# A decoder layer with a mixture of experts: gate weights spread by DMA through HBM instead of by a matmul, expert sums two blocks behind, and another order of work at both ends of cross attention and at the end of the kernel

### What does this kernel compute?

```python
x = _layernorm(x + attn(x))                  # self attention, relative positions
# cross attention, M = 77
dots = jnp.einsum('bhnd,bhmd->bhnm', q, k) * SCALE
attn = jax.nn.softmax(dots, axis=-1)
out = jnp.einsum('bhnm,bhmd->bhnd', attn, v)
x = _layernorm(x + out @ wo.T + bo)
# mixture of experts
gate_probs = jax.nn.softmax(x @ Wg + bg, axis=-1)
_, top_idx = jax.lax.top_k(gate_probs, 2)
selected = gate_probs * one_hot(top_idx).sum(-2)
selected = selected / (selected.sum(-1, keepdims=True) + 1e-08)
h = jax.nn.gelu(jnp.einsum('bsf,efh->bseh', x, W1) + b1)
expert_out = jnp.einsum('bseh,ehf->bsef', h, W2) + b2
x = _layernorm(x + jnp.einsum('bsef,bse->bsf', expert_out, selected))
```

### What was edited?

- The picking matrix and its matmul in each of the 32 steps go, and VectorE's copy out of PSUM with it. The gate's rows, transposed into four bands of one PSUM bank and copied once, are written to HBM and read back for each expert as one transfer that spreads 2,048 values over 128 partitions. The input for the picking matrix is no longer loaded.
- VectorE weights and sums a block two steps behind, not one, over four PSUM banks instead of two.
- After the last units of cross attention the work goes batch by batch and interleaved, the logits too, and the first two chunks of the first expert's first product come before the last logits. TensorE no longer waits for the gate's first step before it.
- Transposing the gate's result takes one PSUM bank and one copy, and the next product no longer waits for that copy. The gate has 25 steps.
- In front of cross attention's loop the first two scores come before the last batch's queries, and their maximum, subtraction and exponential between those queries' stacks.
- At the end of the kernel ScalarE scales 8 of the 16 final tiles, and the last sum comes before the statistics of the third batch.

```diff
-                queries_high(12, 13, 14, 15)
...
+                queries_high(12)
+                exp(0, 0)
+                queries_high(13, 14)
+                exp(0, 1)
+                queries_high(15)
...
+                def at2_T(b):
                     act.wait_ge(s["at2T_ps"], b + 1)
                     act.activation(wide[:, b, :], psum[:, b, :], ACT.Copy).then_inc(s["at2T"], 1)
-                for b in range(B):
-                    if b % 2 == 0:
-                        part = slice(b * T, b * T + 2 * T)
-                        act.wait_ge(s["mv2"], part.stop)
-                        act.activation(rstd[:, part], mv[:, part, 1], ACT.Sqrt,
-                                       bias=epsc[:, 0:1]).then_inc(s["sq2"], 1)
+
+                def root2(b):
+                    part = slice(b * T, b * T + T)
+                    act.wait_ge(s["mv2"], part.stop)
+                    act.activation(rstd[:, part], mv[:, part, 1], ACT.Sqrt, bias=epsc[:, 0:1]).then_inc(s["sq2"], 1)
+
+                def x2_T(b):
                     act.wait_ge(s["x2T_ps"], b + 1)
                     act.activation(x2T[:, S * b:S * b + S], psum[:, 4 + b, :], ACT.Copy).then_inc(s["x2T"], 1)
                     act.activation(x2Th[:, S * b:S * b + S], psum[:, 4 + b, :], ACT.Copy).then_inc(s["x2T_high"], 1)
+
+                finish(B - 1, CU)
+                at2_T(0)
+                finish(B - 1, CU + 1)
+                at2_T(1)
+                at2_T(2)
+                finish(B - 1, CU + 2)
+                finish(B - 1, CU + 3)
+                root2(0)
+                at2_T(3)
+                root2(1)
+                x2_T(0)
+                root2(2)
+                x2_T(1)
+                root2(3)
+                x2_T(2)
+                x2_T(3)
...
+                query_stacks(10, 11)
+                shift(0, 0)
+                query_stacks(12)
+                shift(0, 1)
+                query_stacks(13, 14, 15)
 
...
+                def sums2(b):
+                    residual_and_stats((b,), s["y2_ps"], s["res2"], s["st2"], ready=s["x1bo"])
+                    means(range(T * b, T * b + T), s["st2"], s["mv2"])
+
+                def hat2(b):
+                    normalise(range(T * b, T * b + T), x2, s["sq2"], s["rstd2"], s["x2"], b + 1)
+
+                def low2(b):
                     v.wait_ge(s["x2T_high"], b + 1)
                     v.tensor_tensor(x2Tl[:, S * b:S * b + S], x2T[:, S * b:S * b + S],
                                     x2Th[:, S * b:S * b + S].bitcast(F32), ALU.subtract).then_inc(s["x2T_low"], 1)
+
+                for u in range(CU, CU + 3):
+                    finish(B - 1, u)
+                sums2(0)
+                for u in range(CU + 3, CU + CLEAD):
+                    finish(B - 1, u)
+                sums2(1)
+                hat2(0)
+                sums2(2)
+                hat2(1)
+                sums2(3)
+                low2(0)
+                hat2(2)
+                hat2(3)
+                low2(1)
+                low2(2)
+                low2(3)
...
+                pe.wait_ge(s["k_band"], 4)
+                pe.wait_ge(s["v2"], B)
+                scores(0, 0)
+                pe.wait_ge(s["x1T"], B)
+                scores(0, 1)
                 queries(3)
...
+                def logits(b):
+                    if b == 0:
+                        pe.wait_ge(s["x2T_high"], 1)
+                        pe.wait_ge(w.consts_in, 16 * 4)
+                    pe.wait_ge(s["x2T"], b + 1)
+                    for i in range(T * b, T * b + T):
+                        last = pe.matmul(psum[:, 4, i * E:(i + 1) * E], x2T[:, i * P:(i + 1) * P], w.wg[:],
                                          start=True, stop=True)
-                last.then_inc(w.logits, 1)
+                    if b == B - 1:
+                        last.then_inc(w.logits, 1)
+
+                def first_hidden(ch):
+                    if ch == 0:
+                        pe.wait_ge(w.split_done, 1)
+                        pe.wait_ge(s["res2"], B)
+                        pe.wait_ge(s["x2T_low"], 1)
+                    parts = (w.w1h, w.w1l), (x2Th, x2Tl)
+                    for a, x in PASSES:
+                        last = pe.matmul(psum[:, ch, :], parts[0][a][:, 0, ch * P:(ch + 1) * P], parts[1][x][:, 0:S],
+                                         start=(a, x) == PASSES[0], stop=(a, x) == PASSES[-1])
+                    last.then_inc(w.hidden_ps, 1)
+
+                finish(B - 1, CU)
+                pe.wait_ge(s["sub"], B * CU)
+                turn_at2(0)
+                finish(B - 1, CU + 1)
+                turn_at2(1)
+                turn_at2(2)
+                cross_out(0)
+                finish(B - 1, CU + 2)
+                cross_out(1)
+                cross_out(2)
+                finish(B - 1, CU + 3)
+                finish(B - 1, CU + 4)
+                turn_at2(3)
+                cross_out(3)
+                turn_x2(0)
+                turn_x2(1)
+                logits(0)
+                logits(1)
+                turn_x2(2)
+                first_hidden(0)
+                logits(2)
+                turn_x2(3)
+                first_hidden(1)
+                logits(3)
...
-        pool.tensor_copy(self.pickw[:, par, :], self.pick[:, bass.ds(e, 1), :].rearrange("p a j -> p (a j)")
-                         ).then_inc(self.picked, 1)
+        pool.wait_ge(self.consts_in, 16 * 4)
...
-        selS = sb("selS", [P, B * S], F32R)
+        selS = sb("selS", [P, S])
+        gate_rows = nc.dram_tensor("gate_rows", (E, B, S), F32).ap()
         accT = x2T[:].rearrange("p (b i) -> p b i", b=B)
         part = sb("part", [P, 2, S])
-        share = sb("share", [P, 2, S])
+        share = sb("share", [P, 2, B * S])
...
+                def bring_share(e, par):
+                    sp.dma_start(share[:, par, :], gate_rows[bass.ds(e, 1)].rearrange("e b i -> e (b i)")
+                                 .to_broadcast([P, B * S])).then_inc(share_in[par], 16)
+
+                sp.wait_ge(s["selS"], 1)
+                for b in range(B):
+                    sp.dma_start(gate_rows[:, b, :], selS[BAND * b:BAND * b + E, :]).then_inc(s["gate_rows"], 16)
+                sp.wait_ge(s["gate_rows"], 16 * B)
+                bring_share(0, 0)
+                bring_share(1, 1)
...
+                        sp.wait_ge(s["weighted"], B * (2 * p + par - 1))
+                        bring_share(2 * p + par, par)
...
+                def scaled(i):
+                    act.activation(fin[:, i, :], psum[:, i // QB, i % QB * P:(i % QB + 1) * P], ACT.Identity,
+                                   bias=shiftc[:, i:i + 1], scale=rstd[:, i:i + 1]).then_inc(s["final_act"], 1)
...
-                    b = k % B
+                    b, par = k % B, k // B
                     v.wait_ge(s["out_ps"], STEPS * p + k + 1)
-                    v.wait_ge(s["share"], STEPS * p + k + 1)
-                    v.scalar_tensor_tensor(part[:, k % 2, :], psum[:, bankY + k % 2, :],
-                                           w.b2[:, bass.ds(2 * p + k // B, 1)], share[:, k % 2, :],
+                    if b == 0:
+                        v.wait_ge(share_in[par], 16 * (p + 1))
+                        v.wait_ge(w.shifts, 2 * p + par + 1)
+                    v.scalar_tensor_tensor(part[:, k % 2, :], psum[:, bankY + k % YS, :],
+                                           w.b2e[:, par:par + 1], share[:, par, S * b:S * b + S],
                                            ALU.add, ALU.mult).then_inc(s["weighted"], 1)
                     v.wait_ge(s["weighted"], STEPS * p + k + 1)
                     v.tensor_tensor(accT[:, b, :], accT[:, b, :], part[:, k % 2, :], ALU.add).then_inc(s["acc"], 1)
 
-                def bring(p, k):
-                    v.wait_ge(s["share_ps"], STEPS * p + k + 1)
-                    v.tensor_copy(share[:, k % 2, :], weight[:, k % 2, :]).then_inc(s["share"], 1)
-
                 def slot(p, k):
                     low(p, k)
-                    if k:
-                        bring(p, k - 1)
-                        add(p, k - 1)
+                    if k >= 2:
+                        add(p, k - 2)
                     elif not first(p):
-                        bring(p - 1, STEPS - 1)
-                        add(p - 1, STEPS - 1)
+                        add(p - 1, STEPS + k - 2)
...
-                            pe.wait_ge(w.picked, 2 * p + par + 1)
-                        pe.matmul(weight[:, k % 2, :], w.pickw[:, par, :], selS[:, b * S:(b + 1) * S],
-                                  start=True, stop=True).then_inc(s["share_ps"], 1)
+                        if first(p) and bankY + k == SEL_BANK:
+                            pe.wait_ge(s["selS"], 1)
+                        if k >= YS or not first(p):
+                            pe.wait_ge(s["weighted"], STEPS * p + k - YS + 1)
                     pe.wait_ge(s["gelu_low"], n + 1)
                     parts = (w.w2h, w.w2l), (hh, hl)
```

(74 more changed lines are left out.)

119 lines of the change are left out of this document (44 added, 75 removed).

### What did one profiled run look like?

How to read it: one execution, slowest core, us unless ns; L and a number is a source line. 1 busy time by engine, 2 the same in 40 slices (tenths; PEclk the granted TensorE clock), 3 DMA queues, 4 the chain that set the end, 5 groups by cost and what they waited for, 6 DMA issues and landing times. The chain is left out here.

```text
span 744.0 us, 16532 instructions
## 1 busy us (share of the span) xinstructions
PE 684.4 (92%) x5708; PEld 507.0 (68%) x5708; DVE 592.3 (80%) x1471; ACT 567.5 (76%) x868; POOL 346.8 (47%) x357
## 2 busy tenths in 40 slices
PE   4889999999999999999988879999689999999993
PEld 1456666666766667666766537888668888888882
DVE  4678788887887888888886778885778888888877
ACT  3667887787878878788754669997388888888881
POOL 4447776677766777667888012215002112221100
PEclk8599999999999999999999999999599999999997
DMA  3899999999999999999970200000001110000001
GB/s 124 333 386 373 392 397 400 395 402 371 380 378 380 382 372 376 383 380 371 384 302 3 86 0 2 1 0 2 0 1 30 28 29 0 28 28 28 1 1 56
DMA packets 33362, 148.56 MB, mean 200 GB/s; under 512 B 5851, under 2 KB 12303, under 8 KB 16911
## 3 DMA queue, kind: packets, MB, share of 16 engines
q1 hardware_dynamic: 32431, 146.63, 51.7%
q10 hardware_dynamic: 864, 1.05, 0.4%
HBM read 75.18 MB, written 72.49 MB: 198 GB/s over the span
## 5 line engine op out<-in xcount | busy, mean ns | idle before, releaser
L299 POOL TENSOR_SCALAR neg<-neg,nmax 128x512 f32<-128x512 f32 x128 | 214.4, 1675 | 94.5 <-DVE nmax L463 91.5
L463 DVE CUSTOM_DVE_ANT_0 neg<-psum,bd 128x512 f32<-128x512 f32 x256 | 175.4, 688 | 62.2 <-PE psum L615 60.5
L362 ACT ACTIVATE staged<-psum 128x1024 f32<-128x1024 f32 x121 | 124.4, 1028 | 54.1 <-PE psum L601 49.8
L369 ACT ACTIVATE probT<-psum 128x512 f32<-128x512 f32 x256 | 150.3, 596 | 17.3 <-PE psum L623 15.0
L623 PE MATMUL psum<-ident,neg 128*128 128x128 f32 x1024 | 153.9, 273 | 3.1 <-POOL neg L299 1.8
L623 PEld LDWEIGHTS psum<-ident,neg 128*128 128x128 f32 x1024 | 125.6, 140 | 30.5 <-issue 8.2
L615 PE MATMUL psum<-ksz,qus 128*128 128x512 f32 x256 | 134.4, 525 | 0.0
L1412 DVE TENSOR_TENSOR hl<-hf,hh 128x512 fp32r<-128x512 f32 x128 | 93.1, 759 | 22.0 <-ACT hh L1368 22.0
L1364 ACT ACTIVATE hf<-psum,b 128x512 f32<-128x512 f32 x128 | 88.6, 692 | 22.7 <-PE psum L1507 13.6
L1368 ACT ACTIVATE hh<-psum,b 128x512 fp32r<-128x512 f32 x128 | 87.6, 685 | 0.0
L601 PE MATMUL psum<-pos,qvs 32*128 32x512 f32 x256 | 64.3, 507 | 16.1 <-issue 10.4
(11 more groups left out here) (167 smaller groups left out, 1166.4 us busy)
## 6 DMA issues: line engine op xcount, KB each, us to landing
bd_rows<-staged SPq DMA_DIRECT2D x64, 1026.0 KB, 6.3
bd<-bd_rows SPq DMA_DIRECT2D x64, 1024.0 KB, 9.5
bd_rows<-staged SPq DMA_DIRECT2D x64, 64.1 KB, 6.5
w<-in_w SPq DMA_DIRECT2D x16, 256.0 KB, 3.0
out<-final SPq DMA_DIRECT2D x4, 256.0 KB, 2.0
wst<-in_wst SPq DMA_DIRECT2D x1, 520.0 KB, 5.0
xr<-in_x SPq DMA_DIRECT2D x2, 256.0 KB, 4.5
xr<-in_x ACTq DMA_DIRECT2D x2, 256.0 KB, 6.8
```

Of the source, the lines that this page charges most:

```text
L299: pool.tensor_scalar(neg[:, n % NEGS, :], neg[:, n % NEGS, :], nmax[:, n % NEGS:n % NEGS + 1], None, ALU.subtract).then_inc(s_sub, 1)
L362: act.activation(staged[:, 2 * hp:2 * hp + 2, r, 1:ROW], psD, ACT.Copy).then_inc(s_row, 1)
L369: act.activation(probT[:, blk % 2, n % 4, :, :], psT[n % 2].rearrange("p (j i) -> p j i", j=QB), ACT.Exp, scale=-1.0).then_inc(s_exp, 1)
L463: v.tensor_tensor_reduce(neg[:, n % NEGS, :], psA[n % 2], bd[:, h % RING, n % QB, :], -SCALE, HUGE, ALU.add, ALU.min, nmax[:, n % NEGS:n % ...
```

### How long did it take before?

| what | value |
|---|---|
| median of 3 runs | 749.5 us (745.41 to 750.85) |
| profiled execution, its own time | 745.82 us |
| span of the profile | 744.0 us |
| mean granted TensorE clock | 0.964 |
| TensorE busy (matmul) | 684.4 us, 92% |
| VectorE busy | 592.3 us, 80% |
| ScalarE busy | 567.5 us, 76% |
| GpSimd busy | 346.8 us, 47% |

### What was expected?

TensorE was taken to bound the experts' steady state, other chains the stretches between stages. Terms 7.4 + 6 + 3.5 + 2.5 + 2.5 = 21.9 us, taken as 21 off 749.5, gave 728.5 us, range 722 to 735.

### Did it help?

Faster: a run takes 1.5% less time than it did.

The changed kernel took 735.99 us (median of 4 runs, 734.89 to 738.08) against 748.67 us (median of 4 runs of the kernel before; the first three of them had 749.5). The ratio is 0.9848, with a 95% interval of 0.9816 to 0.9881: faster by 1.5%, where 728.5 us (722 to 735) was forecast. This ratio is the one of the fast runs; the quotient of the two medians is 0.983 and lies in the interval. The profiled execution took 736.8 us, with a span of 735.0 us.

What follows compares the result with a forecast made beforehand.

Steps and rivals of the forecast that it cites:

- 32 times 0.23 = 7.4 us: Experts' steady state: removing the gate-spreading matmul from each of 32 steps saves 0.23 us each, 7.4 us.
- let the gate start 6 us sooner: End of cross attention: VectorE starts three batches before the last block is done, so the gate starts near 530.5: 6 us.
- The gate's stage: Behind the gate's start: two chunks already made, gate three operations shorter, no wait for copied weights: 3.5 us.
- Scores ahead of the last queries: Before cross attention's loop: early scores bring the first transposes, at 446.2, forward by 2.5 us.
- The end of the kernel: Final tiles: half of VectorE's serial scaling (3.9 and 1.4 us) goes to ScalarE, second last sum comes later: 2.5 us.
- The late sum: Kernel's end: the second last sum comes later, a cost set against the scaling's gain within the 2.5 us.
- The weights' way through HBM: Experts: read-back expected hidden; if late, 3 us stall for each of 8 experts, 766 us; slower by over 1%: 0.02.
- discount for orders that do not fit: Whole forecast: some small orders will not fit as drawn, so the 21.9 us sum was taken as 21 us.

Runs made afterwards that it cites:

- The kernel with the old end: Changed kernel with the end of cross attention put back whole and the first two chunks up back in the expert stage; 732.99 us, ratio 0.9812 to before.

### Why was the prediction right in direction and 7.5 us too low?

The changed kernel took 735.99 us where 728.5 were forecast, just outside the range of 722 to 735. The two traces were cut into stages at instructions that both have: the loop of cross attention, its last output block, the way from there to the gate's first operation, the gate's stage up to the first product after the gate's transposition, the experts' steady state of 30 steps (one expert and one batch each), and the end. By these stages the change is worth 11.2 us.

The main cause of the gain is the experts' steady state, which TensorE bounds: it fell from 172.75 to 163.11 us, 9.6 of the 11.2 us. Two things make it up, and each was run by itself:

- 6.4 us are the matmul that spread the gate's weights. With it left out of 30 of the 32 steps of the kernel before, the step fell from 5.77 to 5.55 us and the stage to 166.37 us. The prediction's term, 32 times 0.23 = 7.4 us for the whole kernel, had this mechanism and nearly this size.
- 3.2 us are start addresses. The change moves all later tiles by a distance that brings them from 32 bytes behind a multiple of 64 to such a multiple. Moved by 32 bytes and nothing else, the kernel before had a stage of 170.15 us and not 172.75, and the changed kernel one of 166.28 us and not 163.11. The prediction had no such term; what moves the tiles is one new tile of 8 bytes, b2e. Neither the prediction nor the change aims at it, so this part of the gain is luck: with the tiles moved back by 32 bytes the changed kernel had a ratio of 0.9901 and not 0.9848 to the kernel before. Which of the moved tiles matters stays open. With VectorE's copy left out the matmuls stayed 0.230 us apart, and with the sums one step behind over two banks 0.227, so neither of these is it.

Step by step for the rest:

- The prediction let the gate start 6 us sooner, since VectorE would sum three batches before the last output block is done. This step failed, and it is the largest miss: the gate starts 2.4 us later (31.7 us after GpSimd's last value copy in cross attention, 29.3 before). VectorE's changed program takes only the first batch before that block; the block itself comes 4.5 us late, as ScalarE's copies and TensorE's output products stand in their queues ahead of the last units. Behind it VectorE works almost without a pause until the last batch is normalised at 533.0, while transposes, logits and the two chunks follow one another on TensorE at a granted clock of 0.5 from 529 until 539.5. With the units ended first the block came 8.25 us after the value copy and not 12.76, and the gate only 0.05 us sooner. With the order of before put back whole the gate came 1.9 us sooner and the gate's stage took 12.64 us, 3.05 us less together; the kernel took 732.99 us (ratio 0.9812, 0.9788 to 0.9837, against 0.9848, 0.9816 to 0.9881). The 0.55 us that remain of the 2.4 are a new wait: the gate's first operation waits for GpSimd to set a tile to zero, and begins 0.67 us after GpSimd's and not 0.12.
- The gate's stage was to be 3.5 us shorter, and was 1.1 (13.81 us and not 14.90). From its first to its last operation the gate is 1.1 us shorter, 9.72 us and not 10.84. But the two chunks made in advance left TensorE so little to do beside it that its granted clock fell to 0.59 in the window from 547 to 550; with them back in the stage TensorE was busy for 2.92 us and not 1.70 in the window from 541 to 544, that from 547 to 550 had 1.00, and the stage took 12.61 us and not 13.81. The prediction took matmuls done early as time won and did not ask what the clock does in the gap that they leave. The Trainium skill, "TensorE: Matmul & The Clock Gate", section "What's actually happening", calls the throttled clock the default that activity releases; these windows agree.
- Scores ahead of the last queries were to give 2.5 us, by the first transposes. They gave 0.8 us (69.3 to 68.5 us for the loop with its start, and the first transposes only 0.1 us sooner), so this term was three times too large. It was set against first transposes that stood late in that one trace, behind a stretch in which TensorE was granted 0.75 and 0.90 of its clock: 9.84 us after the first stage's end, where three later traces of the same code, granted all of the clock, had 8.14 to 8.15 us and the changed kernel 8.02. The windows of before, and of the kernel without the spreading matmul, whose code is the same here (its first stage ends 3.7 us later; the clock, third from the end, is what to compare):

```profile
435.00:440.00 5.00, 3.66 (x8) 1.70 (x9) 2.47 (x6) 2.63 (x4) 1.28 (x1) 0.75 0.00 0
440.00:445.00 5.00, 2.96 (x9) 1.40 (x7) 3.21 (x6) 3.35 (x4) 1.90 (x3) 0.90 0.00 0
```

```profile
435.00:440.00 5.00, 3.84 (x12) 1.56 (x10) 4.93 (x21) 3.99 (x6) 0.92 (x2) 1.00 0.00 0
440.00:445.00 5.00, 4.29 (x13) 2.10 (x12) 2.58 (x4) 3.27 (x6) 0.67 (x1) 1.00 0.00 0
```

- The end of the kernel was to give 2.5 us, by halving VectorE's scaling, and gave 2.1 (19.71 to 17.65). The size is near, but its parts are not those of the prediction. With VectorE's copy (and the spreading matmul) left out of the kernel before, the end was 1.6 us shorter, a term that the prediction did not have. The late sum, whose price it named without a number, costs 1.4 us: with the sums one step behind instead of two the end took 16.27 us. That leaves 2.1 + 1.4 - 1.6 = 1.9 us for the scaling on ScalarE and the new order, an estimate; the scaling was not run alone.
- The weights' way through HBM was named as the strongest way to a slower kernel, and expected to be hidden. It was: from the copy of the gate's rows at 554.3 the first weights were used at 562.4, with VectorE waiting 0.36 us. With the sums one step behind, the wait held VectorE for 7.8 us and TensorE for 2.67 us, once and not for each expert.

The misses add up: 8.4 us at the gate's start, 2.4 in its stage, 1.7 in front of the loop and 0.4 at the end, less 2.2 us that the steady state gave beyond 7.4: 10.7 us, the distance from the sum of 21.9 to the 11.2 of the stages. The prediction's discount for orders that do not fit was 0.9 us. The time itself missed by 7.5 us: the forecast was reckoned from 749.5 us, and 735.99 is 13.5 less. The 2.3 us beyond the stages' 11.2 lie within the scatter of the runs before (745.41 to 750.85 us).

### What carries over to other kernels?

When a diff reorders queues, go through each engine's new queue and ask what stands in front of the item that the next engine waits for; work done earlier counts only if the chain that ends last gets shorter, and a gap that it leaves on TensorE can cost the clock. Before a term is sized from one trace, look at the granted clock of its windows. When a change adds or removes tiles, compare the start addresses of those that TensorE's stage uses, or the comparison measures the layout too.

### What did the runs show of the hardware that was not expected?

- With the later tiles, the gelu's halves hh and hl among them, 32 bytes behind a multiple of 64, dense matmuls of 128x512 came 0.231 us apart on average and not 0.227, 1.4% to 2% of the steady state, at a granted clock of 1.00 in both. It showed in both directions, by an unused tile of 32 bytes: 5.77 to 5.69 us a step one way, 5.44 to 5.55 the other. In the second pair the matmuls whose own operands did not move slowed as much (0.2267 to 0.2314 us) as those that stream hh and hl (0.2267 to 0.2309).
- The granted clock fell for a few us in some traces and not in others of the same code. Around the start of cross attention's loop 1.7 us were lost in the trace of before (0.75 and 0.90 between 435 and 445), 3.0 us in that of the kernel with the old end (0.71 and 0.61 between 445 and 455), 1.4 us in that with the sums one step behind (0.66 between 445 and 450), none in the other seven.
- A transfer that took nearly all DMA engines did not slow the matmuls. The window of the changed kernel in which the first weights landed:

```profile
560.00:564.00 4.00, 4.00 (x19) 3.30 (x19) 2.94 (x5) 3.80 (x6) 0.00 (x0) 1.00 0.98 403
```

The matmuls in it began 0.22 to 0.23 us apart, as elsewhere. The Trainium skill, "SBUF — State Buffer", section "SBUF: two separate sides", says that engine ports and DMA ports cannot contend with each other; this window agrees.
